# ScalarE takes two shared-expert tiles before the router's exponentials, and TensorE does four more quarters before the search

**Trace summary.** One profiled execution on the slowest core, in us unless ns is written; L12 is line 12 of the kernel. 1 busy time (PEld: TensorE's weight loads), 2 busy tenths in 40 slices (PEclk: granted clock), 3 DMA queues, 4 the chain that ended last, 5 costly groups with the idle time before them and its releaser, 6 DMA issues.

```text
span 1304.0 us, 25925 instructions
## 1 busy us (share of the span) xinstructions
PE 1252.0 (96%) x9934; PEld 838.1 (64%) x9934; DVE 1033.2 (79%) x1697; ACT 873.6 (67%) x1673; POOL 280.2 (21%) x432
## 2 busy tenths in 40 slices
PE   7999999998999999999999999998998999999996
PEld 4889889962444444444444444444457999999995
DVE  4678777877899999999999999535666888888884
ACT  3566766722788888888888888763334666667753
POOL 0035444523000200000000000013342333333333
PEclk9999999998899999999999999999998999999998
DMA  5930020064043400000000000104005666666643
GB/s 198 269 45 1 2 58 1 2 74 99 33 56 50 50 2 2 2 2 2 2 2 2 2 2 2 50 17 150 17 14 186 221 196 219 224 204 190 214 116 103
DMA packets 40338, 100.46 MB, mean 77 GB/s; under 512 B 7608, under 2 KB 23540, under 8 KB 33972
## 3 DMA queue, kind: packets, MB, share of 16 engines
q1 hardware_dynamic: 33868, 88.10, 22.5%
q0 software_dynamic: 5856, 8.39, 3.5%
q10 hardware_dynamic: 520, 2.67, 1.7%
HBM read 81.03 MB, written 17.86 MB: 76 GB/s over the span
## 4 chain that ended last, share of the span: by engine, by line
PE 88%; DVE 5%; ACT 3%; POOL 1%; DMA 1%; issue 1%; SPq 0%; ACTq 0%; POOLq 0%; DVEq 0%
PE o_ps L1271 18%; PE gu_ps L89 14%; PE e_ps L1286 11%; PE a_ps L1200 10%; PE d_ps L89 7%; PE scores L89 7%; PE y L89 6%; PE gu_ps L1886 3%; PE turned L672 2%; DVE chunk_max L1382 2%; PE pj L89 1%; ACT xprobs L1370 1%; PE pj L257 1%; PE a_ps L1232 1%; PE a_ps L1221 1%
## 5 line engine op out<-in xcount | busy, mean ns | idle before, releaser
L1370 ACT ACTIVATE xprobs<-e_ps 128x512 f32<-128x512 f32 (+1 forms) x832 | 451.3, 596 | 96.5 <-PE e_ps L1286 91.3
L1382 DVE TENSOR_REDUCE chunk_max<-a_ps 128x2 f32<-128x800 f32 (+1 forms) x512 | 479.7, 988 | 45.6 <-PE a_ps L1200 38.8
L1271 PE MATMUL o_ps<-xprobs,cv 128*32 128x256 f32 (+1 forms) x3328 | 267.8, 394 | 4.8 <-ACT xout_sb L1358 4.3
L1200 PE MATMUL a_ps<-k_stack,q_stack 50*128 50x400 f32 (+1 forms) x768 | 157.5, 397 | 0.0
L1286 PE MATMUL e_ps<-q_stack,k_stack 52*128 52x512 f32 (+1 forms) x624 | 144.3, 444 | 0.0
L1271 PEld LDWEIGHTS o_ps<-xprobs,cv 128*32 128x32 f32 (+1 forms) x3328 | 65.8, 108 | 121.9 <-issue 66.2
L1200 PEld LDWEIGHTS a_ps<-k_stack,q_stack 50*128 50x128 f32 x768 | 73.2, 183 | 80.3 <-issue 34.2
L89 PE MATMUL gu_ps<-xgT,w_parts_gate 128*128 128x256 f32 x768 | 114.7, 286 | 4.4 <-DVE e_product L2177 3.4
L89 PE MATMUL gu_ps<-xgT,w_parts_up 128*128 128x256 f32 x768 | 114.2, 285 | 0.0
L1142 POOL CAST max_part<-neg_max 128x16 fp32r<-128x16 f32 x16 | 3.1, 196 | 483.9 <-DVE neg_max L1396 483.9
L2083 ACT ACTIVATE e_gelu<-gu_ps 128x256 f32<-128x256 f32 x128 | 49.1, 383 | 86.0 <-PE gu_ps L89 86.0
(11 more groups left out here) (283 smaller groups left out, 1832.7 us busy)
## 6 DMA issues: line engine op xcount, KB each, us to landing
w_raw_gate<-in_wg SPq DMA_DIRECT2D x16, 1024.0 KB, 5.2
w_raw_up<-in_wu SPq DMA_DIRECT2D x16, 1024.0 KB, 4.8
w_raw_down<-in_wd SPq DMA_DIRECT2D x16, 1024.0 KB, 4.9
q_stack<-q_parts SPq DMA_DIRECT2D x18, 256.0 KB
k_parts<-cv SPq DMA_DIRECT2D x2, 1602.0 KB
q_parts<-q_part SPq DMA_DIRECT2D x6, 512.0 KB, 3.2
k_stack<-k_parts SPq DMA_DIRECT2D x6, 400.5 KB
k_stack<-k_parts ACTq DMA_DIRECT2D x6, 400.5 KB
```

The costliest lines, as they stand in the source:

```text
L1200: mm = pe.matmul(a_ps[place["chunk", c] % 2][:, BLK * ab:BLK * ab + b - a], queries(s, n, p)[rows, qt * P:(qt + 1) * P], s.k_stack[p // 4] ...
L1271: mm = pe.matmul(o_ps[VW * h:VW * (h + 1), at], s.cv[0:rows, j, G * g + h, :], probs[0:rows, (it * STEPS + j) % 2, h, at], start=(j == 0 a ...
L1370: act.activation(probs[0:rows, (it * STEPS + j) % 2, h, :], e_ps[at % 3][0:rows, :], ACT.Exp).then_inc(exp_done, 1)
L1382: dve.tensor_reduce(chunk_max[:, it % 2, 2 * pair:2 * pair + 2, qt, quarter], a_ps[at % 2][:, :].rearrange("p (a n) -> p a n", a=2)[:, :, ...
```

**Timings so far.**

| | before |
|---|---|
| median of 3 runs | 1311.96 us |
| profiled execution, its own time | 1306.22 us |
| its span | 1304.0 us |
| TensorE busy, share of the span | 96% |
| TensorE share of the chain that ended last | 88% |
| VectorE / ScalarE / GpSimd busy | 79% / 67% / 21% |
| TensorE busy, 897.0 to 905.1 us (around the exponentials) | 5.15 of 8.10 us |
| TensorE busy, 905.1 to 951.0 us (the search) | 45.02 of 45.90 us |
| VectorE busy, 951.0 to 960.0 us (behind the search) | 8.19 of 9.00 us |

**Task.**

```python
x = layernorm(x + self_attention(x))                    # x: 2048 tokens x 256
x = layernorm(x + cross_attention(x, ctx_1024, mask))   # 16 heads, 1601 keys
# feed-forward: 16 experts, each takes its own C = 256 best tokens
scores = softmax(flat_x @ gate_w.T, axis=-1).T          # 16 x 2048
topk_weight, topk_idx = top_k(scores, C)
xg = flat_x[topk_idx]
h = gelu(xg @ Wg.T) * (xg @ Wu.T)
eo = (h @ Wd.T) * topk_weight[..., None]
out = zeros.at[topk_idx].add(eo)
# and a shared expert, 512 wide, for every token
shared = gelu(x @ Sg.T) * (x @ Su.T) @ Sd.T
x = layernorm(x + out + shared)
```

**Change tried.** ScalarE takes gate/up tiles 0 and 1 first, then runs a one-column exponential into a scratch tile, then waits for the shifted logits and runs the router's exponentials. The other tiles follow as before. TensorE's allowance between the transposes of the logits and those of the probabilities goes from 6 to 10 quarters, which is two gate/up pieces more.

```diff
             s_down = sb_early("gate_s_down", [P, QT, D])
+            s_probe = sb_early("gate_exp_table", [P, 1])
...
             mm.then_inc(turned_ready, 1)
-            shared_beside(pe, 6)
+            shared_beside(pe, 10)
             pe.wait_ge(probs_ready, 1)
...
+            for kind, at in SHARED[0:2]:
+                shared_tile(kind, at)
+            act.activation(s_probe[:, :], s.ident[:, 0:1], ACT.Exp)
             act.wait_ge(shifted, 1)
             act.activation(probs[:, :, :], probs[:, :, :], ACT.Exp).then_inc(exp_ready, 1)
             for k, (kind, at) in enumerate(SHARED):
-                shared_tile(kind, at)
+                if k >= 2:
+                    shared_tile(kind, at)
```

**Predicted.** The prediction took ScalarE to hold up TensorE around the exponentials and VectorE's chain to lead behind the search. Its terms, -0.5 + 0.9 - 0.45 us, came to about nothing: 1311.7 us, range 1309.6 to 1313.2 us.

**Outcome.** Change in run time: -0.46%.

The changed kernel takes 1305.92 us (median of 7 runs, 1303.0 to 1308.11), the kernel before 1311.9 us (median of 7, 1310.64 to 1313.42). The ratio is 0.9954 with an interval of 0.9942 to 0.9967: faster by 0.46%. Timed again, the change took 1306.64 us (median of 12) beside 1311.11 us (median of 23); the ratio there is 0.9975 (0.9962 to 0.9988), and the quotient of the two medians is 0.9966. The profiled execution of the kernel before, 1306.22 us, was 4.4 us quicker than the quickest of the first seven runs, so its span of 1304.0 us hides most of the gain beside the 1303.7 us of after. In 53 further executions of the kernel before, the times spread from 1304.41 to 1313.52 us: the profiled one lies near the quick end of that spread.

The account below looks back on a forecast made before the run.

Parts of the forecast that it names:

- The step that failed: Behind the search: less filler later costs nothing; TensorE's wait at the experts' start grows from 1.0 to some 2.7 us.
- the sum: Forecast total over router, search and the way to the tokens: -0.5 + 0.9 - 0.45 us, about nothing.
- The wait of 2.9 us ahead of the search: TensorE idle for ScalarE around the router's exponentials: filled with two gate/up pieces, but transposes only about 0.5 us earlier.
- The exponentials: In the router: behind two takings and a table load, they run near 902.7 instead of 900.25 us.
- the first count: Start of the search: forecast through the probabilities' transposes, starting about 0.5 us earlier than 904.93 us.
- The search: Two odd rounds become rounds of four quarters, 90 quarters instead of 88, some 0.9 us more.
- The way from the last count to the tokens: Between lists and tokens: a gate/up piece of 0.91 us becomes a down piece of about 0.45 us.
- The strongest way that it named: Search rounds wait for VectorE anyway, the whole 2.9 us returns: 1309.0 us; chance of faster by over 0.2%: 0.08.

**Why the prediction was wrong.**

**What makes the change faster.** The largest part is that TensorE no longer stops in the first expert. Before, ScalarE held that expert up while it waited 6.95 us for the second expert's gate weights; TensorE idled 3.43 us behind it and then ran at a granted clock of 0.61 (1000 to 1005 us). After, the weights are asked for 0.6 us ahead of the first expert's first matmul instead of 1.8 us behind it, and the gate/up stage takes 13.1 instead of 16.8 to 17.8 us. Between the profiled executions of before and after these are 4.7 us: the stop of 3.4 us and 2.6 us of half clock behind it, less 1.3 us for a half clock that the change brings at the start of that stage. Two runs bear it out. The kernel before with that load asked for earlier, and the router as it was, took 0.9949 of its time (0.9932 to 0.9967), as much as the whole change gives. The changed kernel with its loads held back until TensorE had done three tiles lost the gain (1.0010, 0.9997 to 1.0022): 1311.76 us, against 1306.64 us without the hold. That hold overshot, with a stop of 4.43 us and a stage 2.1 to 3.1 us longer than before, so it does not say that nothing else pays.

**How the change reaches that load.** Two filler pieces done ahead of the search let TensorE end its shared tiles 2.4 us earlier against the logits. GpSimd's last addition ends 1.6 us earlier (90.2 instead of 91.8 us behind the logits), and SyncE, which issues the stores of those sums ahead of the request for weights, asks 1.32 us later as before. The data was there 2.0 us earlier (98.5 instead of 100.5 us behind the logits), which alone would not cover a stop of 3.43 us. The rest is hidden: the first expert starts 0.7 us later and its first five tiles take 1.3 us longer, so TensorE comes to the point of the stop 2.05 us later. The kernel with the new ScalarE order but the old six quarters of filler asked for the load 1.77 us behind the first expert's start, as before, and TensorE's wait of 3.1 us stayed.

**The step that failed.** The prediction said that less filler behind the search would be worth nothing, since the start of the experts hangs on the gathers, GpSimd's product and the weights' splits, and that TensorE's wait there would only grow, from 1.0 to some 2.7 us. The wait did grow, to 4.1 us, with 1.0 us lost on the way to the first expert and 1.3 us more through the clock behind it, neither of which the sum had. But the sum ended at the start of the first expert. The wait of 3.4 us that stands first in the list of TensorE's waits of before ends 11 us behind that start and hangs on the end of the very filler that the change moves. It was put at nothing without a reason, and the runs showed 3.7 to 4.7 us in its stage.

**A second term, of the clock.** The wait of 2.9 us ahead of the search was priced by its idle time alone, which the later exponentials took back except for 0.5 us. In the execution that the prediction read, the clock stayed full behind it. A second execution of the same kernel ran at granted clocks of 0.54 and 0.78 in the two stretches behind that wait, and from logits to first count took 12.93 us instead of 10.47; the kernel with only the load moved, whose router is that of before, took 12.16 us. In all five traces of kernels with ScalarE's new order it took 9.94 or 9.95 us. So this side is worth 0.5 to 3.0 us. ScalarE's new order alone, without the two pieces, gave 0.9986 (0.9970 to 1.0003), which is not clear of nothing, though its median of 1307.44 us lies 3.0 us under that of before; how much of the gain this side carries stays open to that extent.

**What was right.** Against the execution that the prediction read, the steps inside the router came out as worked out (a quarter is the measure of TensorE's filler: a gate/up piece counts two, a down piece one):
- The exponentials came 2.4 us later against the logits, and the first count 0.53 us earlier (0.5 forecast).
- The search took 0.84 us longer (0.9 forecast, for two rounds that grow to four quarters); without the two pieces ahead it took 44.19 us as before.
- The way from the last count to the tokens took 0.6 us less (0.45 forecast), 0.42 us of it through the shorter piece.

**The strongest way that it named.** The prediction gave 1309.0 us for the case in which the rounds of four quarters wait for VectorE anyway and the chain moves up by the whole 2.9 us that TensorE idled ahead of the search. That is not what happened: the search did grow, and the larger part of the gain lies behind it.

**What adds up.** From the logits to the end of the first expert's gate/up tiles, the first executions differ by 109.15 - 105.15 = 4.0 us: 0.5 ahead of the search, -0.8 in it, 0.6 to the tokens, -1.0 on the way to the first expert, 4.7 in it. The second executions differ by 110.69 - 105.07 = 5.6 us: 3.0, -0.8, 0.6, -0.9 and 3.7. From there to the end the change takes 0.3 to 0.5 us longer, which no run explains. Net of its costs the earlier filler is worth less than its 3.7 to 4.7 us in the first expert: in the traces, the whole change is 1.7 us quicker from the logits to the end than ScalarE's new order alone. The two pairs of timed medians differ by 6.0 and 4.5 us.

**What to carry to other kernels.**

Filler on an idle engine ends somewhere, and what waits for its end (here stores, and behind them, in SyncE's order of requests, the loads of a later stage) moves with it. So follow the chain past the stage that the change touches, to the next wait of the bounding engine, and ask what each wait in the list hangs on. A wait of 2.9 to 4.4 us on TensorE cost up to 2.6 us more here through the clock behind it, for the shortest of them in some executions and not in others: one trace does not show the usual case.

**What the runs showed of the hardware.**

**The clock behind a wait differs between executions.** Behind the same 2.9 us wait the granted clock stayed at 1.00 in one execution, was 0.71 from 905 to 910 us in another, and fell to 0.54 and then 0.78 in a third; the levels are 1.2 and 2.4 GHz, and a mean between them is a stretch at both. The second of these is the kernel before with only the load moved:

```profile
905.00:910.00 5.00, 4.82 (x11) 0.71 0.03 2
```

The Trainium skill, "TensorE: Matmul & The Clock Gate", section "What's actually happening", puts the clock down to a monitor of how busy TensorE has been recently, which does not start afresh with the kernel, so that the moment of a change varies. These runs agree in so far as the same instructions met different clocks.

**A split on VectorE can stand for microseconds beside GpSimd.** One of 128x512 elements took 0.69 us as a rule, but the three up splits ahead of the first expert took 5.35 us together before and 6.36 us after, while GpSimd multiplied and added shared tiles. All instances of that line, kernel after (duration ns min/median/max, first and last start):

```profile
L2151 DVE TENSOR_TENSOR w_parts_gate<-w_raw_gate,w_parts_gate x64: 681/691/694, 973.5 to 1249.8; 128x512 fp32r<-128x512 f32 x64
L2151 DVE TENSOR_TENSOR w_parts_up<-w_raw_up,w_parts_up x64: 679/686/5151, 975.9 to 1255.9; 128x512 fp32r<-128x512 f32 x64
```

The same line of before:

```profile
L2146 DVE TENSOR_TENSOR w_parts_up<-w_raw_up,w_parts_up x64: 680/690/2505, 972.8 to 1256.2; 128x512 fp32r<-128x512 f32 x64
```

One split took 5.15 us after and the longest 2.5 us before. The three together took 5.30 to 5.40 us in the four traces without the two pieces ahead of the search, and 6.28 to 6.36 us in the four with them. With TensorE's filler further ahead, GpSimd's shared tiles followed each other with no idle time behind the gathers, where before it idled twice for ScalarE (0.25 and 0.15 us). That fits the wait of 4.1 us at the start of the first expert, 1.0 us of which is lost on the path; it was read from the traces and not tried. The Trainium skill, "SBUF — State Buffer", section "Who interferes with whom", says that a VectorE instruction with two SBUF inputs contends with a GpSimd instruction that reads SBUF, since its second input comes through a read interface that both share, and calls the shared pair of ports an exclusive lock. The 5.15 us agree with that in kind, and no run here separates it.
